# A graph layer's aggregation moved into the expert phase, and the experts' stages staggered over three experts

**Trace summary.** How to read it: one execution, slowest core, us unless ns; L and a number is a source line. 1 busy time by engine, 2 the same in 40 slices (tenths; PEclk the granted TensorE clock), 3 DMA queues, 4 the chain that set the end, 5 groups by cost and what they waited for, 6 DMA issues and landing times.

```text
span 4041.6 us, 60272 instructions
## 1 busy us (share of the span) xinstructions
PE 3690.1 (91%) x20743; PEld 3168.8 (78%) x20743; DVE 2547.7 (63%) x6038; ACT 2153.9 (53%) x3545; POOL 603.5 (15%) x552
## 2 busy tenths in 40 slices
PE   7768888666759999999999999999999999999999
PEld 5657666555647888888888888888888888888888
DVE  6547777588885656565565655656555565656564
ACT  3433444100005666666666666666666666666666
POOL 3444333466630000000000000000000000000000
PEclk9989999655568999999999999999999999999999
DMA  7554554466640000000000000000000000000000
GB/s 195 173 171 127 146 153 135 137 198 205 185 148 16 11 12 22 12 22 11 22 12 11 22 12 22 11 12 22 11 22 12 22 11 12 22 11 22 12 8 11
DMA packets 195509, 242.21 MB, mean 60 GB/s; under 512 B 55916, under 2 KB 164930, under 8 KB 195274
## 3 DMA queue, kind: packets, MB, share of 16 engines
q1 hardware_dynamic: 144154, 167.28, 13.3%
q0 software_dynamic: 21120, 64.41, 5.0%
q10 hardware_dynamic: 30000, 7.07, 0.9%
HBM read 154.42 MB, written 84.29 MB: 59 GB/s over the span
## 4 chain that ended last, share of the span: by engine, by line
PE 68%; issue 1%; ACT 1%; DVE 0%; DMA 0%; POOL 0%; ACTq 0%; DVEq 0%
PE e_u L1256 43%; PE e_y L1284 22%; PE e_misc L1235 1%; PE e_misc L1229 1%; PE e_misc L1222 1%; PE e_misc L1247 0%; PE e_misc L1241 0%; ACT e_h L1113 0%; ACT e_h_hi L1113 0%; DMA e_xin<-x_table 0%; DVE e_h_lo L1188 0%; DVE e_stats L1138 0%; DVE e_z L1148 0%; DVE e_z_lo L1154 0%; ACT e_z_hi L1100 0%
## 5 line engine op out<-in xcount | busy, mean ns | idle before, releaser
L1188 DVE TENSOR_TENSOR e_h_lo<-e_h,e_h_hi 128x512 fp32r<-128x512 f32 (+1 forms) x1280 | 873.3, 682 | 1095.6 <-ACT e_h_hi L1113 1095.6
L1113 ACT ACTIVATE e_h<-e_u,bn_shift,bn_scale 128x512 f32<-128x512 f32 (+1 forms) x1280 | 986.6, 771 | 815.8 <-PE e_u L1256 815.8
L1113 ACT ACTIVATE e_h_hi<-e_u,bn_shift,bn_scale 128x512 fp32r<-128x512 f32 (+1 forms) x1280 | 975.2, 762 | 0.0
L1284 PE MATMUL e_y<-Wo_hi,e_h_hi 128*128 128x256 f32 x2512 | 702.6, 280 | 2.2 <-DVE e_h_lo L1188 2.2
L1284 PE MATMUL e_y<-Wo_lo,e_h_hi 128*128 128x256 f32 x2512 | 700.9, 279 | 0.0
L1284 PE MATMUL e_y<-Wo_hi,e_h_lo 128*128 128x256 f32 x2512 | 700.6, 279 | 0.0
L1256 PE MATMUL e_u<-e_h_hi,fW_hi 128*128 128x512 f32 (+1 forms) x1280 | 512.1, 400 | 32.8 <-issue 27.6
L1207 DVE SCALAR_TENSOR_TENSOR e_acc<-e_y,e_share,e_acc 128x256 f32<-128x256 f32 x1256 | 519.8, 476 | 2.4 <-PE e_y L1284 2.4
L1256 PE MATMUL e_u<-e_h_hi,fW_lo 128*128 128x512 f32 (+1 forms) x1280 | 500.8, 391 | 0.0
L1256 PE MATMUL e_u<-e_h_lo,fW_hi 128*128 128x512 f32 (+1 forms) x1280 | 500.0, 391 | 0.0
L1256 PE MATMUL e_u<-e_z_hi,fW_lo 128*128 128x512 f32 (+1 forms) x1280 | 500.0, 391 | 0.0
(11 more groups left out here) (163 smaller groups left out, 4466.8 us busy)
## 6 DMA issues: line engine op xcount, KB each, us to landing
h_table<-hrow POOLq DMA_DIRECT2D x40, 528.0 KB, 3.7
g_own<-h_table SPq DMA_DIRECT2D x20, 1056.0 KB, 10.1
h_table<-g_res SPq DMA_DIRECT2D x20, 1032.0 KB, 7.0
g_own<-h_table SPq DMA_DIRECT2D x20, 1032.0 KB, 9.9
x_table<-g_res SPq DMA_DIRECT2D x20, 1024.0 KB, 5.5
xin<-in_x SPq DMA_DIRECT2D x39, 512.0 KB, 3.8
e_xin<-x_table SPq DMA_DIRECT2D x39, 512.0 KB, 3.6
out<-e_acc SPq DMA_DIRECT2D x39, 512.0 KB, 2.8
```

Source lines behind the costliest of these rows:

```text
L1113: ins = nc.scalar.activation(o[:, c, 0:last_w], up[l][:, c, 0:last_w], ACT.Relu, bias=shift[l][:, e, c:c + 1], scale=scale[l][:, e, c:c + 1])
L1188: nc.vector.tensor_tensor(h_lo[l][:, c, 0:w], h[l][:, c, 0:w], h_hi[l][:, c, 0:w].bitcast(F32), ALU.subtract).then_inc(lo_ready[l], 1)
L1284: ins = nc.tensor.matmul(yp[:, j, :], hh[:, c, j * P:(j + 1) * P], ww[:, e, c, :], start=(n == 0), stop=(n == len(terms) - 1))
```

**Starting point.**

- time, median of 3: 4050.2 us
- the profiled execution: its span: 4041.6 us
- TensorE matmuls (PE) busy: 3690.1 us, 91%
- VectorE (DVE) busy: 2547.7 us, 63%
- ScalarE (ACT) busy: 2153.9 us, 53%
- GpSimd (POOL) busy: 603.5 us, 15%
- chain that ended last: line 1256 (`e_u`): 43%
- chain that ended last: line 1284 (`e_y`): 22%

**Computes.**

```python
def gat_conv(x, src, dst, W, a_s, a_d, b, heads, ch):
    h = (x @ W).reshape(-1, heads, ch)
    al_s = jnp.einsum('nhc,hc->nh', h, a_s)
    al_d = jnp.einsum('nhc,hc->nh', h, a_d)
    e = jax.nn.leaky_relu(al_s[src] + al_d[dst], 0.2)
    m = jax.ops.segment_max(e, dst, num_segments=N)
    ex = jnp.exp(e - m[dst])
    denom = jax.ops.segment_sum(ex, dst, num_segments=N)
    alpha = ex / denom[dst]
    out = jax.ops.segment_sum(alpha[:, :, None] * h[src], dst, num_segments=N)
    return out.reshape(-1, heads * ch) + b

# GNN: every row also has an edge to itself
h1 = jax.nn.relu(gat_conv(_layernorm(x), src, dst, W1, as1, ad1, b1, 4, 64))
x = x + gat_conv(h1, src, dst, W2, as2, ad2, b2, 1, 256)

# experts, on z = layernorm(x); 8 experts, all of them for every row
w = jax.nn.softmax(z @ Wr + br, axis=-1)
h = jax.nn.relu(_bn(jnp.einsum('bfd,edh->bfeh', z, fW1) + fb1, g1, be1, m1, v1))
h = jax.nn.relu(_bn(jnp.einsum('bfeh,ehk->bfek', h, fW2) + fb2, g2, be2, m2, v2))
y = jnp.einsum('bfeh,ehd->bfed', h, Wo) + bo
out = x + jnp.einsum('bfed,fe->bfd', y, w)
```

**Change tried.** The second layer's aggregation is no longer a phase. Its work goes through `gather` in the expert phase, for the row group two ahead of the one whose experts run, in groups of 4 tiles with one set of buffers; its sums are added in `xin`, and `x2_table` is gone. The destination rows are gathered too (`gad`), so the transposed selection and its matmuls are gone; the two weight sums ride along as two more columns of the sums' matmuls. All of this shares the two PSUM banks of `misc` with the normalisation. Each expert now has three slots (first layer of e+1, second layer of e, output of e-1), so that 24 slots of a row group carry the pieces of `norm` (one group ahead) and `gather` (two ahead); the split hidden activations have two buffers each. Two rounds of `gather` and one of `norm` precede the first expert. `W1x` and `W2x` are freed ahead of the expert phase. The diff, cut to its core:

```diff
@@ -142,8 +142,6 @@
         starts_i = sb(top, "starts_i", [1, NT], I32)
         bad = sb(top, "bad", [P, 1])
         bad_i = sb(top, "bad_i", [1, 1], I32)
-        W1x = sb(top, "W1x", [P, KD, W1COLS])
-        W2x = sb(top, "W2x", [P, HID // P, W2COLS])
...
-        phase_edges_and_layer1(locals())
-        phase_edge_by_edge(locals(), 1)
-        phase_aggregate(locals(), 1)
+        with ExitStack() as tables:
+            W1x = sb(tables, "W1x", [P, KD, W1COLS])
+            W2x = sb(tables, "W2x", [P, HID // P, W2COLS])
+            phase_edges_and_layer1(locals())
+            phase_edge_by_edge(locals(), 1)
+            phase_aggregate(locals(), 1)
         phase_edge_by_edge(locals(), 2)
-        phase_aggregate(locals(), 2)
         phase_experts(locals())
...
         h = [T(f"h{l}", [P, KH, SUPER * P]) for l in (1, 2)]
-        h_hi = [T(f"h{l}_hi", [P, KH, SUPER * P], F32R) for l in (1, 2)]
-        h_lo = [T(f"h{l}_lo", [P, KH, SUPER * P], F32R) for l in (1, 2)]
+        h_hi = [[T(f"h{l}_hi{p}", [P, KH, SUPER * P], F32R) for p in range(2)] for l in (1, 2)]
+        h_lo = [[T(f"h{l}_lo{p}", [P, KH, SUPER * P], F32R) for p in range(2)] for l in (1, 2)]
         up = [ps(ctx, f"e_u{l}", [P, KH, 512]) for l in (1, 2)]
         yp = ps(ctx, "e_y", [P, SUPER, D])
         misc = ps(ctx, "e_misc", [P, 2, 512])
         x_loaded = [S(f"x_loaded{b}") for b in range(2)]
         out_stored = [S(f"out_stored{b}") for b in range(2)]
...
+        def tile_rows(t, s, rows=SROWS):
+            return t[bass.ds(s * SROWS, rows), :].rearrange("(j p) d -> p j d", p=P)
+
+        def supers(eng, before, body):
+
+
+            before()
             body(0, 0, 0)
             body(1, 1, 0)
-            turns = (NSUPER - 1) // 2
+            turns = (NSUPER - 4) // 2
             with eng.Fori(1, turns) as k:
                 body(2 * k, 0, k)
                 body(2 * k + 1, 1, k)
             for i in range(2 * turns, NSUPER):
                 body(i, i % 2, i // 2)
 
+        def experts(eng, stages, between, gather, norm):
+
+
+            def before():
+                for s in range(2):
+                    for n in range(NE * SLOTS):
+                        gather(s, s, 0, n)
+                for n in range(NE * SLOTS):
+                    norm(0, 0, 0, n)
+                between(0, 0, 0)
+
+            def body(i, b, k):
+                for e in range(NE):
+                    for q in range(SLOTS):
+                        stages[q](i, b, k, e)
+                        if exists(i + 1):
+                            norm(i + 1, 1 - b, k + b, e * SLOTS + q)
+                        if exists(i + 2):
+                            gather(i + 2, b, k + 1, e * SLOTS + q)
+                if is_last(i):
+                    stages[2](i + 1, 1 - b, k + b, 0)
+
+            supers(eng, before, body)
+
         block = ctx.enter_context(nc.Block())
 
...
         def _(sp):
-            def load(i, b, k):
-                wait_count(sp, acc_ready, i - 1)
-                if isinstance(i, int) and i == last:
-                    sp.dma_start(xin[b][:, 0:1, :], row_view(v["x2_table"], i, P, 1)).then_inc(x_loaded[b], 16)
+            def load(s, b, k):
+                wait_count(sp, x2_ready, 2 * s)
+                sp.dma_start(own[:], tile_rows(table, s)).then_inc(own_loaded, 16)
+                wait_count(sp, acc_ready, s - 1)
+                if is_last(s):
+                    sp.dma_start(xin[b][0:TAIL, 0, :], v["x"][N - TAIL:N, :]).then_inc(x_loaded[b], 16)
                 else:
-                    sp.dma_start(xin[b][:], row_view(v["x2_table"], i)).then_inc(x_loaded[b], 16)
-
...
         @block.gpsimd
         def _(pool):
-            def power(i, b, k):
+            nc.gpsimd.memset(news[:], 1.0).then_inc(news_set, 1)
+            nc.gpsimd.tensor_scalar(windows[:, :, 1], windows[:, :, 1], N - 1, None, ALU.min).then_inc(clamped, 1)
+            pool.wait_ge(clamped, 1)
+
+            def power(i):
                 pool.wait_ge(var_ready, i + 1)
                 nc.gpsimd.tensor_tensor(rstd[:], vare[:], v["eps_half"][:, 0:SUPER], ALU.pow).then_inc(rstd_ready, 1)
-            ring(pool, NSUPER, power, lambda i, b, k: None)
+
+            def fetch(s, b, k):
+                wait_count(pool, sums_ready, 2 * s)
+                nc.gpsimd.tensor_copy(sources[:], windows[:, bass.ds(s * G, G), 0])
+                nc.gpsimd.tensor_copy(targets[:], windows[:, bass.ds(s * G, G), 1]).then_inc(list_copied, 1)
+                hold(pool, list_copied, s + 1, v["waits_passed"])
+                for j in range(G):
+                    for rows, ids in ((gat, sources), (gad, targets)):
+                        pool.indirect_dma_start(rows[:, j, :], None, table,
+                                                bass.IndirectOffsetOnAxis(ap=ids[:, j:j + 1], axis=0)).then_inc(gathered, 16)
+                pool.wait_ge(x_loaded[b], 16 * k + 16)
+                nc.gpsimd.tensor_tensor(xin[b][:], xin[b][:], v["b2_row"][:].unsqueeze(1).broadcast_to([P, SUPER, D]),
+                                        ALU.add).then_inc(xb_ready, 1)
+
+            def before():
+                fetch(0, 0, 0)
+                fetch(1, 1, 0)
+                power(0)
+
+            def body(i, b, k):
+                if exists(i + 1):
+                    power(i + 1)
+                if exists(i + 2):
+                    fetch(i + 2, b, k + 1)
+
...
+            def gather(s, b, k, n):
+                if n == 18:
+                    act.wait_ge(df_ready, s + 1)
+                    nc.scalar.activation(ex[:], df[:], ACT.Exp).then_inc(ex_ready, 1)
+
...
-            def relu(l, i, e, last_w):
+            def relu(l, i, e):
+                w = width(i) * P
                 for c in range(KH):
                     act.wait_ge(u_ready[l], (i * NE + e) * KH + c + 1)
-                    for o in (h[l], h_hi[l]):
-                        ins = nc.scalar.activation(o[:, c, 0:last_w], up[l][:, c, 0:last_w], ACT.Relu,
+                    wait_count(act, lo_ready[l], (i * NE + e - 1) * KH + c + 1)
+                    for o in (h[l], h_hi[l][e % 2]):
+                        ins = nc.scalar.activation(o[:, c, 0:w], up[l][:, c, 0:w], ACT.Relu,
                                                    bias=shift[l][:, e, c:c + 1], scale=scale[l][:, e, c:c + 1])
                     ins.then_inc(hi_ready[l], 1)
 
-            def step(i, b, k, e):
-                if e >= 0:
-                    relu(1, i, e, width(i) * P)
+            def next_first(i, b, k, e):
                 if e + 1 < NE:
-                    relu(0, i, e + 1, width(i) * P)
-                elif not (isinstance(i, int) and i == last):
-                    relu(0, i + 1, 0, width(i + 1) * P)
-
-            experts(act, ahead, step)
+                    relu(0, i, e + 1)
+                elif not is_last(i):
+                    relu(0, i + 1, 0)
+
+            experts(act, (next_first, lambda i, b, k, e: relu(1, i, e), lambda i, b, k, e: None),
+                    lambda i, b, k: relu(0, i, 0), gather, norm)
 
...
-
-            def ahead(i, b, k, n):
+            dve.wait_ge(news_set, 1)
+
+            def gather(s, b, k, n):
+                if n == 8:
+                    chain_g.round(s)
+                    wait_count(dve, sums_ready, 2 * s)
+                    for j in range(G):
+                        nc.vector.tensor_scalar(sel[:, j, :], iota_row[:], place[:, bass.ds(s * G + j, 1)], None, ALU.is_equal)
+                    nc.vector.tensor_scalar(rep[:], place[:, bass.ds(s * G, G)], 1.0, None, ALU.mult)
+                    dve.wait_ge(gathered, 16 * 2 * G * s + 16 * 2 * G)
+                    nc.vector.tensor_tensor(sc[:, 0], gat[:, :, AL_S], gad[:, :, AL_D], ALU.add)
+                    chain_g.link(nc.vector.tensor_tensor(sc[:, 1], gad[:, :, AL_S], gad[:, :, AL_D], ALU.add))
+                    nc.vector.scalar_tensor_tensor(out=sc[:], in0=sc[:], scalar=SLOPE, in1=sc[:], op0=ALU.mult,
+                                                   op1=ALU.max).then_inc(sc_ready, 1)
+                if n == 11:
+                    dve.wait_ge(rows_ready, s + 1)
+                    nc.vector.tensor_copy(rows_t[:], misc[0:G, 0, 0:2 * P].rearrange("r (s e) -> r s e", s=2)).then_inc(rows_taken, 1)
+                    dve.wait_ge(rows_taken, s + 1)
+                    chain_g.link(nc.vector.tensor_tensor(news[:, 1:P], rows_t[:, 1, 1:P], rows_t[:, 1, 0:P - 1], ALU.not_equal))
+                    chain_g.link(nc.vector.tensor_scalar(pen[:], news[:, 0:P + 1], -BIG, None, ALU.mult))
+                    chain_g.link(nc.vector.tensor_tensor_scan(run[:], pen[:, 0:P], rows_t[:, 0, :], -BIG, ALU.add, ALU.max))
+                    nc.vector.tensor_tensor_scan(back_t[:, ::-1], pen[:, 1:P + 1][:, ::-1], run[:, ::-1], -BIG, ALU.add,
+                                                 ALU.max).then_inc(runs_ready, 1)
+                if n == 17:
+                    dve.wait_ge(max_ready, s + 1)
```

(159 more changed lines are left out.)

77 lines of the change are left out of this document (43 added, 34 removed).

**Effect.** Change in run time: -7.8%.

The changed kernel takes 3733.0 us (median of 4 runs, 3731.4 to 3737.8) beside 4050.75 us for the kernel before: ratio 0.9217, 95% interval 0.9203 to 0.9230. It is 7.8% faster, some 318 us. The profiled executions have spans of 4041.6 and 3735.1 us, 306.5 us apart. Most of the rest lies in how much the kernel before varies: its runs beside the experiments have medians of 4045.0 and 4044.3 us. The changed kernel was not run again beside the experiments, so that differences of a few us between their medians and 3733.0 us say nothing by themselves; the traces decide there.

What follows compares the result with a forecast made beforehand. TensorE was taken to bound the expert phase, while no engine was full in the dissolved phase. 4050 - 400 for that phase + 101 of added TensorE work = 3751, plus a few us of waits: 3755 us, range 3725 to 3825.

Steps and rivals of the forecast that it cites:

- The phase goes: minus 400 us: Ahead of the experts: the first expert matmul starts near 825 us instead of 1225.9, minus 400 us.
- two rounds of gathering one after the other: Before the experts, with one gather buffer: first ends some 13 us after 766, second 27 us later, near 806.
- TensorE pays for it: plus 101 us: Expert phase: sums of four tiles and four small transposes add about 2.6 us per row group, 101 us over 39.
- That the added TensorE work shows in full: Expert phase: TensorE is the limit, busy 2748 of 2778 us, so all 101 us of added work enter the sum.
- That VectorE's added work and GpSimd's addition are hidden: Expert phase, per row group: VectorE's 10 us on 42 fit in 74; GpSimd's addition costs it 2.3 us, mostly hidden.
- The 4 us that were added for waits: Whole kernel: a few us for waits on top of 3751, giving 3755 us.
- That the stagger hides it: Expert phase: the stagger gives TensorE's inputs about three slots' head start, which should mostly hide VectorE's stretched operations.
- The strongest way to slower: Expert phase: fixed slots, shared PSUM banks; TensorE waits over 7.7 us per group, time 4070 us; slower had chance 0.03.
- the first term: The dissolved aggregation phase ahead of the experts: minus 400 us from 4050.

**Why the prediction was right.**

**Main cause.** The second layer's aggregation was a phase of its own that no engine filled, and it cost 456 us: with it left out, the old kernel took 3588.9 us instead of 4045.0. The changed kernel does the same work for 144 us (3733.0 against 3588.9 us): the experts start 51 us later, since two rounds of gathering stand ahead of them, and last some 100 us longer, since beside the experts only TensorE's time counts. VectorE's part of it raises its busy time in the expert phase from 1647 of 2778 us to 2033 of 2917 us, and TensorE doesn't wait for it. The old phase ran at a granted clock of 0.59; what it would have cost at the full clock was not tested.

**The phase goes: minus 400 us.** From the start of layer 1's last matmul to the first expert matmul it was 483.9 us and is 82.1 us, 401.8 less. The forecast of two rounds of gathering one after the other, with the first expert matmul near 825 us, was nearly met: 818.3 us, 59 us after the first scores, as forecast; the scores came 7 us earlier. Against 1225.9 us that is 407.6 less, and 5.8 us of it come from layer 1, which has the same instructions and started its last matmul earlier in this profile (736.2 against 742.0 us; in eight traces of these kernels it lies between 731 and 742 us).

**TensorE pays for it: plus 101 us.** Measured 101.1 us, but partly made of other parts than said. The prediction put all of it on the gathering: four tiles' sums and four small transposes, 2.6 us per row group. They took about 90 us. It counted 1.1 us for the sums of two tiles, a modelled duration that reaches past the next matmul's start. The next matmul starts 0.68 us after the first of their instructions and the one behind it 0.19 us late, which makes 0.87 us, and issuing these matmuls twice added just that, 66.3 us for 76 pairs. Another 33 us came from what the prediction didn't have: the experts' own matmuls are slower, by 28 us in the hidden layers (233.1 ns from start to start instead of 229.3) and by some 5 us in the output. With 32 bytes of padding ahead of the weights and 32 ahead of the activations the hidden layers' took 228.6 ns, so that the placement of the tiles in SBUF does this. Freeing `W1x` and `W2x` had moved the weights, and the gathering's tiles moved the activations; with the tiles freed but no gathering they took 230.3 ns. The output's matmuls slowed down under the padding, from 116.8 to 119.6 ns, and the expert phase gained 14 us. Against the 90 and the 33 us stand 10 us less at the loop's turns and some 12 us less at other changes between kinds of matmul, which weren't taken apart. The total was right partly by luck.

**That the added TensorE work shows in full.** Right but for the loop's turns: with the sums' matmuls issued twice the kernel took 3800.4 us, 67 us more. TensorE's work grew by 66.3 us in the expert phase, and the phase by 57.0; 9.4 us came back at the turns.

**That VectorE's added work and GpSimd's addition are hidden.** Right: VectorE's added 10 us per row group are 52 on 42, and TensorE has no wait for it. With the addition cut to four elements the kernel took 3732.1 us, unchanged; it had cost VectorE 1.3 us per row group, where 2.3 were forecast. The 4 us that were added for waits didn't come; TensorE's idle time in the expert phase is 24 us, where it was 30.

**That the stagger hides it.** The prediction gave the staggered order of stages, which has TensorE's inputs ready some three slots early, as what hides VectorE's work. It does so only in small part. With the old order of stages inside the changed kernel, the second buffers kept, it took 3758.0 us, 25 us more (20 us of it in the expert phase); the stagger alone, with the aggregation left a phase, took 4034.4 us, 0.2% less than before. The strongest way to slower, TensorE waiting over 7.7 us in each group for a time of 4070 us, was far off even in the old order: 0.5 us. The 4070 us don't come out of its own terms either: 7.7 us in each of 39 groups on top of 3751 make 4051, where the gain is just gone.

**The size.** 3755 us were forecast, 3733 came. Of the 22 us, 4 are waits that weren't there and 7.6 the first term (400 where the traces give 407.6). Some 6 are the base: the sum began from 4050 us, 8.4 above the span of the profiled execution that gave all its terms, while the changed kernel's profiled execution took 3737.8 us, only 2.7 above its span. The last 5 lie between that execution and the median.

**What to carry to other kernels.**

A phase in which no engine is full can be put under one that a single engine fills. Its price there is that engine's share of the work, and what must be done ahead before the two can overlap: here 90 us of TensorE and 51 us for two rounds of gathering instead of a phase of 456 us. Cost the share from start to start of the instructions, not by their modelled durations, and look one instruction further than the next: here 0.68 us to the next start was 0.87 us in truth, which issuing the work twice confirmed. Leave the order of the stages for later, for here it was worth 0.7%. Removing or adding a tile moves every tile behind it; compare the matmuls' distance from start to start before and after, as it cost 33 us here beside 90 us of added work.

**What the runs showed of the hardware.**

- The same fp32r matmuls with 512 columns followed each other every 229.3, 233.1 or 228.6 ns, those with 256 columns every 116.1, 116.8 or 119.6 ns, by where weights and activations lie (by the tiles' sizes rounded up to 32 bytes: both at 0 modulo 64 bytes; weights at 32, activations at 0; both at 0 again, at other addresses). In a fourth kernel, without gathering and with both at 32, it was 230.3 and 116.9 ns. The granted clock was 1.00 of 2.4 GHz, the full level, in the expert phase of all four. In the changed kernel the distance hardly depends on what the others do at the time (233.0 ns under a busy VectorE, 232.8 under an idle one; 233.7 and 233.0 for GpSimd). Since the first and third case differ in the output's matmuls though both are at 0 modulo 64, that modulus isn't the whole rule, and the rule stays open.
- A row of four instructions for two tiles' fp32 sums (258 columns) has 1.03 us. The instructions start 217 ns apart, the next matmul starts 0.68 us after the first of them, and the one behind it after another 0.42 us instead of 0.23. The cost is 0.87 us; a second copy of the same four added as much.
- A 128x1024 addition on GpSimd takes 2.4 us and makes a VectorE operation of 0.69 us last 1.92 us. In the whole trace it is 38 operations, of 1.9 to 3.5 us.
